# Image patches, norms and projections in one pipeline, and dense matmuls in the first attention steps

**Profiler page.** How to read it: one execution, slowest core, us unless ns; L and a number is a source line. 1 busy time by engine, 2 the same in 40 slices (tenths; PEclk the granted TensorE clock), 3 DMA queues, 4 the chain that set the end, 5 groups by cost and what they waited for, 6 DMA issues and landing times.

```text
span 663.5 us, 26548 instructions
## 1 busy us (share of the span) xinstructions
PE 525.4 (79%) x9566; PEld 464.9 (70%) x9567; DVE 471.8 (71%) x1429; ACT 399.1 (60%) x1051; POOL 343.0 (52%) x458
## 2 busy tenths in 40 slices
PE   0588359943798899889988878983099999999994
PEld 0478358942576677677777767762099999999994
DVE  6588425343568889788997888865468878787783
ACT  0032023520678889788887887872077777777772
POOL 9358643220046877678886887787212222222222
PEclk9699856975689999899998999996589999999997
DMA  9500122553324444444443444310312222222220
GB/s 225 119 4 1 50 60 87 157 160 65 69 55 90 99 99 101 89 97 86 97 100 87 100 99 98 81 43 23 89 47 71 59 65 70 64 58 70 58 56 6
DMA packets 102916, 52.30 MB, mean 79 GB/s; under 512 B 65938, under 2 KB 98450, under 8 KB 102821
## 3 DMA queue, kind: packets, MB, share of 16 engines
q1 hardware_dynamic: 92498, 40.77, 27.7%
q0 software_dynamic: 8032, 8.38, 4.1%
q10 hardware_dynamic: 2290, 1.86, 1.1%
HBM read 34.43 MB, written 17.20 MB: 78 GB/s over the span
## 4 chain that ended last, share of the span: by engine, by line
PE 52%; DVE 11%; POOL 10%; DMA 9%; issue 8%; ACT 5%; SPq 3%; ACTq 1%; POOLq 0%; DVEq 0%
PE bank L1835 11%; PE bank L1629 5%; PE bank L1722 5%; PE bank L1709 3%; DMA txt<-in_x_txt 3%; PE bank L1813 3%; PE bank L1712 3%; PE bank L1814 3%; PE bank L1815 3%; PE bank L1818 3%; PE bank L1817 3%; DMA vimg<-vt 2%; POOL otl L843 2%; ACT pa L905 2%; PE bank L1516 2%
## 5 line engine op out<-in xcount | busy, mean ns | idle before, releaser
L854 POOL DMA_INDIRECT out<-res,r x49 | 48.4, 987 | 139.2 <-DVE res L1469 135.9
L905 ACT ACTIVATE pa<-bank,seen_now 119x468 f32<-119x468 f32 x128 | 83.1, 649 | 48.0 <-PE bank L1629 46.9
L1040 ACT ACTIVATE hf<-bank,b1T 128x128 f32<-128x128 f32 x294 | 81.1, 375 | 33.7 <-PE bank L1818 33.7
L1294 DVE TENSOR_REDUCE mxa<-bank 119x3 bf16<-119x468 f32 x128 | 81.6, 637 | 19.6 <-PE bank L1642 19.1
L1629 PE MATMUL bank<-moving,k1T 32*55 32x156 f16 (+1 forms) x768 | 71.0, 238 | 18.4 <-ACT pa L905 9.1
L1835 PE MATMUL bank<-w_hi,hh 128*128 x294 | 72.3, 246 | 0.0
L1835 PE MATMUL bank<-w_lo,hh 128*128 x294 | 72.3, 246 | 0.0
L1835 PE MATMUL bank<-w_hi,hl 128*128 x294 | 72.3, 246 | 0.0
L1462 DVE TENSOR_TENSOR hl<-hf,hh 128x384 f16<-128x384 f32 x98 | 54.6, 559 | 24.4 <-ACT hh L1045 22.7
L1629 PEld LDWEIGHTS bank<-moving,k1T 32*55 32x55 f16 (+1 forms) x768 | 43.3, 105 | 38.1 <-issue 27.3
L1629 PE MATMUL bank<-q,tabm 32*64 32x156 f16 (+1 forms) x768 | 69.7, 234 | 0.0
(11 more groups left out here) (274 smaller groups left out, 2095.9 us busy)
## 6 DMA issues: line engine op xcount, KB each, us to landing
wstage<-in_L_ffn_W SPq DMA_DIRECT2D x32, 192.0 KB
r<-routed SPq DMA_DIRECT2D x49, 96.5 KB, 1.9
wstage<-in_L_ffn_W SPq DMA_DIRECT2D x16, 288.0 KB, 4.1
pimg<-pt SPq DMA_DIRECT2D x10, 416.2 KB
xi<-in_x SPq DMA_DIRECT2D x6, 576.0 KB, 13.2
part<-pimg SPq DMA_DIRECT2D x32, 83.2 KB
moving<-pimg SPq DMA_DIRECT2D x32, 83.2 KB
tok<-txtd SPq DMA_DIRECT2D x32, 59.5 KB
```

Source lines behind the costliest of these rows:

```text
L905: act.activation(pa[a.slot(2)][j][:], bank[4][0:NAT, 0:HG * SK], ACT.Exp, scale=float(D) ** -0.5 / QK_SCALE ** 2, bias=gone).then_inc(exp_ ...
L1040: last = act.activation(hf[s][:, fc, :], bank[2 + 2 * s + c][:, m * P:(m + 1) * P], ACT.Gelu, bias=b1T[:, bass.ds(ex * FC + fc, 1)], scale ...
L1294: dve.tensor_reduce(mxa[f.slot(2)][0:NAT, :, 32 * j + DH], bank[7][0:NAT, 0:HG * SK].rearrange("p (g n) -> p g n", g=HG), AX.X, ALU.max).t ...
```

**Timings so far.**

| what | value |
|---|---|
| median of 3 runs | 664.17 us |
| profiled execution, own time | 665.38 us |
| its span in the trace | 663.5 us |
| granted TensorE clock, mean | 0.892 |
| busy PE / DVE / ACT / POOL | 525.4 / 471.8 / 399.1 / 343.0 us |
| chain that ended last: PE / DVE / POOL / DMA | 52% / 11% / 10% / 9% |
| 0 to 160 us: busy PE / DVE / ACT / POOL | 94.9 / 85.4 / 38.0 / 75.8 us |
| 0 to 160 us: granted clock by 20 us | 1.00, 0.66, 1.00, 0.91, 0.50, 0.65, 0.91, 0.62 |

**Computes.**

```python
# tokens of an image: 36 patches of 16 x 16 x 3, and a class token; D = 192
x = patches(img)                                    # [32, 36, 768]
x = layernorm(x) * ln1_g + ln1_b
x = x @ W_lin + b_lin                               # [32, 36, 192]
x = layernorm(x) * ln2_g + ln2_b
x = concat([cls, x]) + pos_embedding                # [32, 37, 192]
# tokens of a text: a table of 119 atoms
t = (cfg[x_txt] != 0) @ sub_e + max(cfg[x_txt] - 1, 0) @ occ_e
h = concat([x, t])                                  # [32, 165, 192]
# attention of 12 heads of 16; softmax over the heads' axis 2, and k takes the place of v
q, k, v = split(layernorm(h) @ w_qkv)
a = softmax(q . k * D ** -0.5, axis=2)
h = h + (a . k) @ w_out
# experts: the best of 8 by logits, times its probability
xt = layernorm(h)
p = softmax(xt @ Ws + bs)
y = gelu(xt @ W1[e] + b1[e]) @ W2[e] + b2[e]        # e = argmax p
out = h + y * max(p)
```

**Modification.** The patches, the second norm, the norm of the attention and the projections of one window form one pipeline. A tile is now a window (96 rows) instead of three images, so there are 13 tiles with that of the atoms, which has the class token as a 120th row. The image rows are no longer written to memory and read back before the projections. The weights of the patch embedding are centred over rows and columns, so that the pixels need no subtraction of a mean, and the norm's factor is applied behind the product. Each product has one bank instead of two. The values and the logits are one product of 200 columns. The parts of a half are stored in ten transfers, and the first four loads of the attention are issued in the pipeline. In steps 0 to 4 of the attention TensorE does sixteen matmuls of 512 columns a step, whose result is not read.

The core of the diff:

```diff
 # SyncE
+            def window_out(i):
+                h, w = divmod(i, G)
+                sp.wait_ge(tile_v, i + 2)
+                sp.dma_start(vimg[h * IH:(h + 1) * IH, 1 + w:NIMG:G, :], vt[w][:]).then_inc(win_out[w], 16)
+            def parts_out(h):
+                for done in (tile_k1, tile_k2, tile_q1, tile_ql, tile_qm):
+                    sp.wait_ge(done, 1 + G * (h + 1))
+                sp.wait_ge(cls_put, h + 1)
+                for i in (slice(0, XS), slice(XS, IH)):
+                    for x in range(5):
+                        sp.dma_start(pimg[h * IH + i.start:h * IH + i.stop, :, x * HG * NIMG:(x + 1) * HG * NIMG]
+                                     .rearrange("i p n -> p i n"),
+                                     pt[h][:, x, i].rearrange("p i g n -> p i (g n)")).then_inc(part_out[h], 16)
...
-            images_out(0)
+            for i in range(G):
+                window_out(i)
+            parts_out(0)
...
-            images_out(1)
-            for t in range(1, TILES):
...
-                sp.dma_start(pimg[tile_images(t)].rearrange("i p n -> p i n"),
-                             pt[t % PT][:, 0:ni].rearrange("p i w g n -> p i (w g n)")).then_inc(tile_out[t % PT], 16)
-                sp.dma_start(vimg[tile_images(t), :, 0:VW - D].rearrange("i r d -> (i r) d"), vt[t % PT][0:n, :])\
-                    .then_inc(tile_out[t % PT], 16)
+            for i in range(G, NWIN):
+                window_out(i)
+                if i == G + 1:
+                    for n in range(XS):
+                        load(Turn(n))
+            parts_out(1)
             sp.wait_ge(b2_split, 1)
             sp.dma_start(b2x[1:2, :], b2low[:]).then_inc(b2_low_in, 16)
-            sp.wait_ge(txt_out, 16)
+            for h in range(2):
+                sp.wait_ge(part_out[h], 160)
+            for w in range(G):
+                sp.wait_ge(win_out[w], 32)
 # GpSimd
+            def y_deviation(i):
+                pool.wait_ge(y_square, i + 1)
+                pool.tensor_scalar(vary[:, i:i + 1], sumy[:, i:i + 1], 1.0 / D, EPS, ALU.mult, ALU.add).then_inc(y_rstd, 1)
+                pool.wait_ge(y_rstd, 2 * i + 1)
+                pool.tensor_tensor(rstdy[:, i:i + 1], vary[:, i:i + 1], halfs[0:PR, 0:1], ALU.pow).then_inc(y_rstd, 1)
+            def tile_scale(t):
+                n = tile_rows(t)
+                less = tab[0:n, E:EN] if t == 0 else vt[(t - 1) % G][:, H * 32 + E:H * 32 + EN]
+                pool.wait_ge(tile_mean, t + 1)
+                pool.tensor_scalar(less, mvp[0:n, t, 0:1], -1.0, None, ALU.mult)
+                pool.tensor_scalar(varp[0:n, t:t + 1], mvp[0:n, t, 1:2], EPS, None, ALU.add).then_inc(tile_rstd, 1)
+                pool.wait_ge(tile_rstd, 4 * t + 1)
+                pool.tensor_tensor(rstdp[0:n, t:t + 1], varp[0:n, t:t + 1], halfs[0:n, 0:1], ALU.pow).then_inc(tile_rstd, 1)
+                pool.wait_ge(tile_rstd, 4 * t + 2)
+                pool.tensor_tensor(stdp[0:n, t:t + 1], varp[0:n, t:t + 1], rstdp[0:n, t:t + 1], ALU.mult).then_inc(tile_rstd, 1)
+                pool.wait_ge(tile_rstd, 4 * t + 3)
+                pool.tensor_scalar(stdp[0:n, t:t + 1], stdp[0:n, t:t + 1], 1.0 / W_SCALE, None, ALU.mult).then_inc(tile_rstd, 1)
+            patch_deviation(0)
+            for j in range(NT0 + 3):
+                if j >= 3:
+                    tile_second(j - 3)
...
+                if 0 <= j - 2 < NWIN:
+                    place(j - 2)
+                if j + 1 < NWIN:
+                    patch_deviation(j + 1)
+                if 0 <= j - 1 < NWIN:
+                    y_deviation(j - 1)
+                if 0 <= j - 1 < NT0:
+                    tile_scale(j - 1)
 # VectorE, the loop of the pipeline
+            for j in range(NT0 + 3):
+                if 0 <= j - 3 < NT0:
+                    tile_stacks(j - 3)
+                if 0 <= j - 2 < NT0:
+                    tile_normal(j - 2)
+                if 0 <= j - 2 < NWIN:
+                    y_scale(j - 2)
+                if j + 1 < NWIN:
+                    stats_of_patches(j + 1)
+                if 0 <= j - 2 < NT0:
+                    tile_rest(j - 2)
...
+                if 0 <= j - 1 < NWIN:
+                    y_out(j - 1)
+                if 0 <= j - 1 < NT0:
+                    tile_moments(j - 1)
 # ScalarE, the loop of the pipeline
+            for j in range(NT0 + 3):
+                if 0 <= j - 3 < NT0:
+                    tile_values(j - 3)
+                if j < NWIN:
+                    patch_turned(j)
+                if 0 <= j - 2 < NT0:
+                    tile_round(j - 2)
+                if j + 1 < NWIN:
+                    patch_window(j + 1)
+                if 0 <= j - 1 < NWIN:
+                    y_squares(j - 1)
...
+                if 0 <= j - 2 < NT0:
+                    tile_firsts(j - 2)
 # TensorE
+            for j in range(NT0 + 2):
+                if j < NWIN:
+                    patch_transpose(j)
+                if 0 <= j - 2 < NT0:
+                    tile_transpose(j - 2)
+                if 0 <= j - 1 < NWIN:
+                    patch_embed(j - 1)
+                if 4 <= j < 9:
+                    small_product(j)
+                if 0 <= j - 2 < NT0:
+                    tile_project(j - 2)
...
+            def fill(l):
+                if l.c < 5:
+                    for _ in range(4):
+                        pe.matmul(bank[3][:], sel[:], wo_hi[:].rearrange("p g d -> p (g d)")[:, 0:512], start=True, stop=True)
             def step(l, m, q, a, w, p, n, s):
                 scores(a, m, 0)
+                fill(l)
...
                 scores(a, m, 1)
+                fill(l)
...
                 scores(a, m, 2)
+                fill(l)
...
                 scores(a, m, 3)
+                fill(l)
```

More of the change, by code:

```diff
@@ L262, in build @@
         IH = B // 2
[L263 to L281, removed]
+        with ExitStack() as late:
+            b2r = late.enter_context(nc.sbuf_tensor("b2r", [1, E * D], F32))
+            b2low = late.enter_context(nc.sbuf_tensor("b2low", [1, E * D], F16))
+        xi = [sbe(f"xi{i}", [PR, C, PATCH * IMG]) for i in range(2)]
+        wlg = sbe("wlg", [P, 2 * C, D])
+        rowm = sbe("rowm", [P, 2 * C])
         g1 = sbe("g1", [P, 2, C])
@@ L285, in build @@
         bias_all = sbe("bias_all", [P, D])
+        biasm = sbe("biasm", [P, 1])
+        mean_w = sbe("mean_w", [P, P])
+        sti = sbe("sti", [PR, NWIN, C, 6])
+        mvi = sbe("mvi", [PR, NWIN, 2])
+        vari = sbe("vari", [PR, NWIN])
+        rstdi = sbe("rstdi", [PR, NWIN])
+        xni = [sbe(f"xni{i}", [PR, C * 2, P]) for i in range(2)]
+        xTi = [sbe(f"xTi{i}", [P, C * 2, PR]) for i in range(2)]
+        yi = [sbe(f"yi{i}", [PR, D]) for i in range(2)]
+        sumy = sbe("sumy", [PR, NWIN])
+        vary = sbe("vary", [PR, NWIN])
+        rstdy = sbe("rstdy", [PR, NWIN])
         g2_all = sbe("g2_all", [P, D])
         b2_all = sbe("b2_all", [P, D])
[L288 to L296, removed]
+        posr = sbe("posr", [PR, G, D])
         cfg_s = sbe("cfg_s", [NAT, NCFG])
-        cfg2 = sbe("cfg2", [NAT, 2, 32])
-        cfgT = sbe("cfgT", [32, 2, NAT])
+        cfg2 = sbe("cfg2", [NAT + 1, 2, 32])
+        cfgT = sbe("cfgT", [32, 2, NAT + 1])
         emb = sbe("emb", [NCFG, 2, D])
[L301 to L318, removed]
+        clsp = sbe("clsp", [2, D])
+        to_last = sbe("to_last", [2, NAT + 1])
         txt = sbe("txt", [B, P], I32)
@@ L321, in build @@
         txt_neg = sbe("txt_neg", [B, P])
+        txtT = sbe("txtT", [P, B])
+        mask = sbe("mask", [B, NAT], F16)
+        stp = sbe("stp", [P, NT0, 6])
+        mvp = sbe("mvp", [P, NT0, 2])
+        varp = sbe("varp", [P, NT0])
+        rstdp = sbe("rstdp", [P, NT0])
+        stdp = sbe("stdp", [P, NT0])
+        xnp = [sbe(f"xnp{i}", [P, D]) for i in range(2)]
+        xh = [sbe(f"xh{i}", [DK, 2, NAT + 1], F16) for i in range(2)]
+        xl = [sbe(f"xl{i}", [DK, 2, NAT + 1], F16) for i in range(2)]
+        kh = [sbe(f"kh{i}", [P, HG * (NAT + 1)], F16) for i in range(2)]
+        wvl_hi = sbe("wvl_hi", [DK, 2, D + E], F16)
+        wvl_lo = sbe("wvl_lo", [DK, 2, D + E], F16)
+        b1r = sbe("b1r", [E * FC, P])
+        spare0 = sbe("spare0", [P, 1])
+        vt = [sbe(f"vt{i}", [PR, VW]) for i in range(G)]
+        with ExitStack() as early:
+            wl = early.enter_context(nc.sbuf_tensor("wl", [P, 2, C, D], F32))
+            wqkv = early.enter_context(nc.sbuf_tensor("wqkv", [DK, 2, 2 * D], F32))
+            wdup = early.enter_context(nc.sbuf_tensor("wdup", [DK, 2, 2 * H, 2, DH], F32))
+        pt = [sbe("pt0", [P, 5, IH, HG, NIMG], F16)]
+        with nc.sbuf_tensor("same", [P, B, NAT], BF16) as same:
+            pass
+        pt.append(sbe("pt1", [P, 5, IH, HG, NIMG], F16))
         embed_ctx.close()
@@ L571, in load @@
                 src = l.c if l.r is None else l.lin(1)
-                if 0 < l.c < HEAD and l.c % PER == 0:
-                    tiles_out(sp, 1 + l.c // PER)
```

(182 more changed lines are left out.)

706 lines of the change are left out of this document (239 added, 467 removed).

**Outcome.** New time over old: 1.0573, so slower.

The kernel after takes 704.7 us (median of 10 runs, 696.16 to 711.37), the kernel before 663.96 us beside it. The ratio of the two is 1.0573 (95% interval 1.0523 to 1.0622): the change makes the kernel slower by 5.7%. The profiled execution of after took 708.27 us, 3.6 us above the median, with a span of 706.2 us; that of before took 665.38 us with 663.5 us. So the two traces differ by 42.7 us, and the question is where those lie.

A forecast was written before the change was run, and what follows sets the result against it. The prediction took a chain of three stages before the experts, replaced by one pipeline working as a ring, to set the time: 664.2 + 1 (later pipeline end) - 8 (earlier loads) - 2 (clock) = 655 us, between 635 and 674 us.

The forecast's parts named there:

- The weights' preparation: Before the pipeline's first turn: centring the weights and preparing the values delays the first normalised tile to an estimated 42 us.
- GpSimd's share of a turn: In each pipeline turn: nine tiny operations at about 0.65 us, the positions and one masked copy make 7.0 us on GpSimd.
- Eight microseconds a turn for the ring: Pipeline before the attention: single banks make the engines' work a ring; thirteen turns of 8 us end at 146 us.
- Eight microseconds saved between the last tile and the first weighing of values: Between projections and attention: four loads going out earlier save about 8 us of 29, although ten stores still precede the values.
- Two microseconds from the dense matmuls: At the attention's start: the dense matmuls should lift the clock, 0.53 there, worth about 2 us.
- The way to the other side: In the pipeline: TensorE at half clock, 10 us a turn, 26 us more, kernel 681 us; slower by over 0.5%: 0.22.

**Why the prediction was wrong.**

The forecast was 655 us, a gain of 9; measured were 704.7 us, a loss of 41. The main cause is twofold. The one pipeline is a ring, in which each engine waits for the one before it, that takes 9.06 us a turn, with scattered copies and a patch product in it, so that the projections end 23.4 us later than before; and the stores behind it have rows of 222 bytes, which hold the attention's start back by another 9.6 us and slow its first images. The proof is the kernel in which these three things alone were changed (copies that write runs of six elements, the patch product ahead of the tile's transposes, stores with rows of 1,110 bytes): with its first tile as late as before the fixes (51.25 us) it takes 648.1 us, ratio 0.9706 to the kernel before.

- **The weights' preparation, taken to delay the first normalised tile to 42 us.** It came at 51.23 us. The last small load that TensorE waits for, the class token's, landed at 25.9 us; then products of the weights on TensorE, their centring on VectorE, and 11 us of GpSimd's list followed one another. The term was 9 us too small. No run starts the pipeline earlier, so what this is worth by itself is not shown.
- **GpSimd's share of a turn, taken as 7.0 us and as the fullest list.** It measured 5.2 us, the sum of its eleven mean durations. I had charged 0.65 us for each tiny operation; five of the nine measured about 0.2 us. GpSimd waited for the rest of each turn. TensorE, VectorE and ScalarE, taken as 5 to 6 us, were busy for 6.3, 5.3 and 4.8 us a turn.
- **Eight microseconds a turn for the ring.** This is the step that failed first. It measured 9.06 us (from the first to the last normalised tile in twelve turns), and the last tile, begun from 51.2 us on, ended at 168.2 us and not at 146. I had priced the copies from the kernel before, where they wrote contiguous columns (a masked copy of 333 columns in 0.624 us), and did not look at where the new ones write: every sixth element of two bytes. 288 columns took 1.15 to 1.37 us on ScalarE and VectorE, 1.34 us on GpSimd. With runs of six alone they took 0.46 to 0.65 us, and the turn 6.62 us; TensorE's granted clock over the turns was then 0.95 instead of 0.81, so a part of that gain comes with the clock. I also had not followed TensorE's list inside a turn: with the patch product alone moved ahead of the tile's transposes the turn took 7.91 us, at a clock of 0.79. And the mean hides one turn of 13.63 us, in which 32 small matmuls that count atoms (3.29 us) stood in TensorE's list and the clock was 0.59; the other eleven took 8.64 us on the mean.
- **Eight microseconds saved between the last tile and the first weighing of values.** This is the largest single error, and the step's price was nothing: I named the ten stores in half a sentence and gave them no time. From the end of the last tile to the first weighing, 29 us went by before the change; I forecast 21 us, and 41 us were measured (209.12 minus 168.21 us). Four image loads did go out ahead of the last stores, as forecast (149.46, 151.92, 154.37 and 156.82 us), but in time only the fourth was earlier than before (119.49, 147.90, 153.32 and 160.34 us), and they were not what the attention waited for: it waited for a small transfer, weights and values, which all stand behind the ten stores in SyncE's queue, the weights and values also behind a wait until these stores have landed. With rows of 1,110 bytes in two stores a half instead of ten, and nothing else of the order changed, the loads behind them went out 19 us earlier, and the kernel took 692.8 us.
- **Two microseconds from the dense matmuls.** Right for the kernel before: added to it alone, they gave a ratio of 0.9963 (0.9928 to 0.9999), and the granted clock between 160 and 180 us, which was 0.53, became 1.00. For the changed kernel it is not shown: without them it took 716.5 us, 12 us more, but 6.2 of the 8.2 us between the two traces lie ahead of the first of them.
- **The way to the other side**, a ring of 10 us with TensorE at half clock and 681 us, named the ring, but only a part of its reason: the turn of 9.06 us lies midway between the two forecasts, and the granted clock over the turns was 0.81, between half and full. It left out the copies' writes and the stores.

The terms add up: 9 us for the late start, 13 us for thirteen turns of a microsecond more, and 20 us for the stores are 42 of the 50 us between forecast and measurement. The traces put 6 us more into the attention's steps behind the fifth image, where the two kernels do the same operations, but the score matmuls of the changed one read their tables from one tensor instead of three. These 27 images took 234.5 and 237.6 us in the two traces with the old tables, at a granted clock of 0.99, and 238.7 to 242.4 us in the six with the new one, at 0.96 to 0.99; no reason was found. One mark was misnamed in the forecast, and no sum depends on it: what it calls the first scores, at 165.31 us, are the first exponentials on ScalarE.

The gains also did not add up one by one: the columns alone brought the last tile forward by 31 us and the kernel by 12, because SyncE was then still issuing the first half's stores and the four early loads. Two costs in a row hide each other; by the medians each fix alone showed 12 us, all three 57 us. By the ratios to the kernel before, measured beside each, the single fixes are worth 6 to 9 us, with intervals that overlap the changed kernel's (1.0523 to 1.0622) at its lower end; for all three (0.9649 to 0.9764) there is no such doubt.

**What to carry to other kernels.**

Price a copy by the addresses that it writes in the new layout, and not by its element count in the old one; a layout that suits one window's writes is paid for by each copy, and again by the rows of the store behind it. Where one pipeline replaces stages, write down the ring from one projection to the next, engine by engine in the order of their lists, before adding busy times: here no engine was full at 9 us a turn. And ask of every queue what stands behind the new transfers: an early load gains nothing if the last one needed stands behind a slow store.

**What the runs showed of the hardware.**

Writing 288 elements of two bytes at a step of twelve bytes cost 2 to 2.5 times as much as writing them in runs of six, on three engines alike: 1.37 against 0.64 us and 1.17 against 0.48 us on ScalarE, 1.15 against 0.46 and 1.20 against 0.52 us on VectorE, 1.34 against 0.65 us on GpSimd. The Trainium skill, page "SBUF — State Buffer", section "Door 1: The DMA port swizzle", says that an access that crosses to another line of 16 bytes pays, and that two hits a line are needed for full speed; the trace agrees with that, since by an estimate from the page's 16 bytes a step of twelve makes 1.3 hits a line. The same paragraph gives 8 as the free stride for bf16, a type of two bytes, and there the trace, with float16, differs: a step of six was not free.

Stores with rows of 222 bytes moved 79 to 88 GB/s, those with rows of 1,110 bytes 311 GB/s in their fullest five microseconds, and with the short rows single issues on SyncE's queue took up to 5.39 us in the changed kernel and 6.15 us in the run with the patch product moved; with the long rows none of them from 90 to 215 us took over 2.3 us. The number of stores was changed with the rows. The Trainium skill, page "DMA: Bandwidth & Descriptors", section "Specifications", gives 512 bytes as the least for full rate, and the two rates lie on the two sides of it.

From 120 to 160 us the same instructions of the ring ran at granted clocks of 0.84 and 0.67 in two kernels that differ only behind it, with turns of 9.06 and 9.80 us on the whole. What decides between the two was not found.
